# Attention mixing with keys-values as 32-column weights and the queries as the moving side

**Profiler page.** The page is one execution under the profiler, slowest core; times in us unless marked ns, Lnnn a source line. Parts: engine busy times, 40 slices in busy tenths (PEclk is TensorE's granted clock), DMA queues, the critical chain, the costliest instruction groups (busy, mean ns, idle before and its releaser), DMA issues.

```text
span 931.6 us, 14312 instructions
## 1 busy us (share of the span) xinstructions
PE 810.3 (87%) x5212; PEld 526.9 (57%) x5212; DVE 648.6 (70%) x1299; ACT 491.1 (53%) x783; POOL 392.9 (42%) x376
## 2 busy tenths in 40 slices
PE   5788989998989988889997865879898899889996
PEld 5644544544445444444443422769797787777874
DVE  4859768878788787887787795877676735444442
ACT  0766767776677775776565543334343443233322
POOL 1036448774667755785344443235252430000000
PEclk9569999999999999999998996999997999999999
DMA  5000000000000000000000000100000000000000
GB/s 125 0 1 1 1 1 1 1 1 1 0 1 1 1 25 1 1 1 1 1 1 12 26 1 0 33 1 1 1 1 1 1 6 1 17 22 13 14 13 25
DMA packets 9410, 8.33 MB, mean 9 GB/s; under 512 B 4979, under 2 KB 7587, under 8 KB 9343
## 3 DMA queue, kind: packets, MB, share of 16 engines
q1 hardware_dynamic: 5887, 6.51, 2.5%
q10 hardware_dynamic: 3456, 0.93, 0.7%
HBM read 5.04 MB, written 2.30 MB: 8 GB/s over the span
## 4 chain that ended last, share of the span: by engine, by line
PE 54%; DVE 18%; issue 10%; POOL 9%; ACT 7%; DMA 1%; ACTq 0%; POOLq 0%; DVEq 0%
PE p_y L815 19%; PE bank L1755 14%; PE bank L1773 5%; POOL ringB L381 4%; DVE ringA L641 3%; ACT geluf L463 3%; PE bank L1861 3%; PE p_l L781 3%; POOL ringA L381 3%; PE bank L1797 2%; DVE ringB L641 2%; DMA y<-in_L_tok_cw 1%; PE bank L1667 1%; DVE bstA L684 1%; PE bank L1799 1%
## 5 line engine op out<-in xcount | busy, mean ns | idle before, releaser
L815 PE MATMUL p_y<-ringA,wT 128*128 128x500 f16 (+1 forms) x1095 | 255.8, 379 | 16.6 <-ACT y L487 8.8
L381 POOL CAST ringA<-geluf 128x1000 f16<-128x1000 f32 x114 | 156.2, 1372 | 87.1 <-ACT geluf L463 45.3
L815 PEld LDWEIGHTS p_y<-ringA,wT 128*128 128x128 f16 x1095 | 100.7, 98 | 131.5 <-issue 21.1
L641 DVE TENSOR_TENSOR ringA<-geluf,ringA 128x1000 f16<-128x1000 f32 x114 | 148.1, 1301 | 19.0 <-POOL ringA L381 18.3
L487 ACT COPY y<-p_y 128x500 f32<-128x500 f32 (+1 forms) x204 | 110.4, 542 | 92.1 <-PE p_y L815 91.7
L815 PE MATMUL p_y<-ringB,wT 128*128 128x500 f16 (+1 forms) x621 | 141.8, 372 | 7.2 <-DVE ringB L641 3.1
L463 ACT ACTIVATE geluf<-p_l,coef 128x1000 f32<-128x1000 f32 x96 | 113.8, 1186 | 27.8 <-DVE ringA L641 21.8
L463 ACT ACTIVATE geluf<-y,coef 128x1000 f32<-128x1000 f32 (+1 forms) x84 | 100.9, 1201 | 50.6 <-DVE ringB L641 24.4
L684 DVE BATCH_NORM_STATS2 bstA<-y 128x6 f32<-128x500 f32 (+2 forms) x124 | 80.3, 648 | 48.8 <-ACT y L487 47.6
L381 POOL CAST ringB<-geluf 128x1000 f16<-128x1000 f32 x62 | 87.1, 1405 | 59.6 <-ACT geluf L463 47.5
L815 PEld LDWEIGHTS p_y<-ringB,wT 128*128 128x128 f16 x621 | 57.7, 99 | 74.3 <-issue 12.9
(11 more groups left out here) (347 smaller groups left out, 1243.3 us busy)
## 6 DMA issues: line engine op xcount, KB each, us to landing
y<-in_x SPq DMA_DIRECT2D x2, 844.4 KB
out<-fcn SPq DMA_DIRECT2D x4, 281.2 KB
out<-fcn SPq DMA_DIRECT2D x3, 279.0 KB
y<-in_L_tok_cw ACTq DMA_DIRECT2D x4, 192.0 KB, 7.7
fcn<-in_L_ffn_w_fc SPq DMA_DIRECT2D x1, 576.0 KB, 4.0
front<-in_L_ffn_w_proj SPq DMA_DIRECT2D x1, 384.0 KB, 3.5
front<-in_L_attn_W_qkv SPq DMA_DIRECT2D x1, 288.0 KB, 3.0
front<-in_L_ffn_w_proj SPq DMA_DIRECT2D x1, 192.0 KB, 3.8
```

Source lines behind the costliest of these rows:

```text
L381: pool.tensor_copy(ring_rows(u, 0, 2, first_row(u)), split_ap(geluf, u)).then_inc(hi_done, 1)
L641: v.tensor_tensor(ring_rows(u, 1, 2, first_row(u)), split_ap(geluf, u), ring_rows(u, 0, 2, first_row(u)), ALU.subtract).then_inc(lo_done, 1)
L815: last = pe.matmul(o, lhs, rhs, start=(m == 0), stop=(m == len(ops) - 1))
```

**Timings so far.**

- median of 3 runs: 932.87 us (928.59 to 933.04)
- the profiled execution: 933.37 us, span 931.6 us
- PE (TensorE matmul): 810.3 us busy (87%)
- DVE (VectorE): 648.6 us busy (70%)
- ACT (ScalarE): 491.1 us busy (53%)
- POOL (GpSimd): 392.9 us busy (42%)
- chain that ended last: PE 54%, DVE 18%, issue 10%, POOL 9%, ACT 7%
- TensorE's granted clock: 0.947 of full speed on average

**Reference program.**

```python
q1 = softmax_kernel_features(q, proj_mat, is_query=True)    # exp features, 44 per head
k1 = softmax_kernel_features(k, proj_mat, is_query=False)
kv = jnp.einsum('bhnm,bhnd->bhmd', k1, v)
ksum = jnp.sum(k1, axis=2)
z = 1.0 / jnp.einsum('bhnm,bhm->bhn', q1, ksum)
out = jnp.einsum('bhnm,bhmd->bhnd', q1, kv) * z[..., None]  # the "mixing"
out = jnp.transpose(out, (0, 2, 1, 3)).reshape(B, N, C)
return out @ W_proj + b_proj
```

**Modification.** The keys-values become the weights: `kvm[:, 0]` holds, for each head pair, 32 columns of values (2 heads x 16 channels), `kvm[:, 1]` the key sums repeated over the same 32 columns. The queries of a half, 375 tokens, move. Head pair g writes partitions 32·(g mod 4) and following, so the result stands with channels on partitions, as the projection wants it, and so do the denominators, one for each channel and token. VectorE takes reciprocals of 64 x 375 and 128 x 375 denominators per half and multiplies. The transposes on TensorE and the copies on ScalarE are gone. The mixing is done at steps 0 and 3 instead of at steps 0 to 5. `kvm` has no second copy for the next batch any more, and the padding of `atT[1]` is set later.

```diff
-    kvmask = sb("kvmask", [2 * M, GR, 2 * VW])
-    kvm = sb("kvm", [2 * M, 2, GR, 2 * VW])
+    kvmask = sb("kvmask", [2 * M, 2])
+    kvm = sb("kvm", [2 * M, 2, GR, 2 * HD])
...
-    MIXED, MIXED_T, PROJ, FORWARD = (0, 1), 4, (5, 6), (2, 3)
+    MIXED, SUMS, SECOND, PROJ, FORWARD = 0, 1, 4, (5, 6), (2, 3)
...
# GpSimd, in its last loop
+                if r == 1 and b == B:
+                    kv_mm.wait(pool, B - 2, R)
+                    q_eps.wait(pool, 0, units(b, r)[-1] + 1)
+                    pool.memset(atT[1][E1:C, :, :], 0.0).then_inc(padded, 1)
...
# ScalarE, mix_step
-            if b < B and 0 <= s - 1 < R:
-                r = s - 1
-                mixed_turned_mm.wait(act, b, r + 1)
-                attn_out_mm.wait(act, b, r - 1)
-                S.copy(atT[0][:, r % 2, :], bank[0:C, MIXED_T, 0:P]).then_inc(mixed_turned_kept.sem, 1)
-                S.copy(atT[1][0:E1, r % 2, :], bank[0:E1, MIXED_T, 128:128 + P]).then_inc(mixed_turned_kept.sem, 1)
...
# VectorE, weights
-            if b >= 2:
-                mixed_mm.wait(v, b - 2, R)
-            v.tensor_tensor(kvm[:, b % 2, :, :], kvt[:, b % 2, :].rearrange("p (g c) -> p g c", g=GR), kvmask[:, :, :], ALU.mult).then_inc(kvm_kept.sem, 1)
+            mixed1_mm.wait(v, b - 1, 2)
+            for k, (at_, step_) in enumerate(((0, 1), (HD, 0))):
+                last = v.tensor_tensor(kvm[:, k, :, :].rearrange("p g (a d) -> p g a d", a=2), buf(kvt, 2 * M, [[2 * VW, GR], [VW, 2], [step_, HD]], off=b % 2 * HEADS * VW + at_),
+                                       buf(kvmask, 2 * M, [[0, GR], [1, 2], [0, HD]]), ALU.mult)
+            last.then_inc(kvm_kept.sem, 1)
...
# VectorE, mix_step
-            if b < B and s < R:
-                r = s
-                mixed_mm.wait(v, b, r + 1)
-                mixed_turned_mm.wait(v, b, r - 1)
-                o = bank[0:P, MIXED[r % 2], 0:HEADS * VW].rearrange("p (h c) -> p h c", c=VW)
-                link(v, v.reciprocal(zr[:, r % 2, :], o[:, :, HD]))
-                v.tensor_tensor(at[:, r % 2, :].rearrange("p (h d) -> p h d", d=HD), o[:, :, 0:HD],
-                                buf(zr, P, [[1, HEADS], [0, HD]], off=r % 2 * HEADS), ALU.mult).then_inc(mixed_kept.sem, 1)
+            if b < B and s in (0, 3):
+                half = s // 3
+                sum1_mm.wait(v, b, half + 1)
+                v.reciprocal(share[0:E1, 1, :], bank[0:E1, SECOND, 0:HALF]).then_inc(share1_kept.sem, 1)
             for f, work in ahead(b, s):
                 forward(f, work)
             if b >= 1 and s == 0:
                 norm2(b - 1, 1)
+            if b < B and s in (0, 3):
+                sum0_mm.wait(v, b, half + 1)
+                link(v, v.reciprocal(share[:, 0, :], bank[:, SUMS, 0:HALF]))
+                mixed0_mm.wait(v, b, half + 1)
+                attn_out_mm.wait(v, b - 1, 3 * half + 3)
+                v.tensor_tensor(atT[0][:, half, :], bank[:, MIXED, 0:HALF], share[:, 0, :], ALU.mult)
+                mixed1_mm.wait(v, b, half + 1)
+                v.tensor_tensor(atT[1][0:E1, half, :], bank[0:E1, SECOND, 0:HALF], share[0:E1, 1, :], ALU.mult).then_inc(mixed_kept.sem, 1)
...
# TensorE, mix_step
-            if b < B and s < R:
-                r = s
-                if r == 0:
+            if b < B and s in (0, 3):
+                half = s // 3
+                if half == 0:
                     kvm_kept.wait(pe, b, 1)
-                    q_eps.wait(pe, b, 12)
...
-                mixed_kept.wait(pe, b, r - 1)
-                for g in range(GR):
-                    last = pe.matmul(bank[0:P, MIXED[r % 2], g * 2 * VW:(g + 1) * 2 * VW], q1T(b, g, r * P, P), kvm[:, b % 2, g, :], start=True, stop=True)
-                last.then_inc(mixed_mm.sem, 1)
+                q_eps.wait(pe, b, 6 * half + 6)
+                mixed_kept.wait(pe, b, half)
+
+                def mix(k, g, to):
+
+                    j = g % 4
+                    return pe.matmul(bank[32 * j:32 * j + 32, to, 0:HALF], kvm[:, k, g, :], q1T(b, g, half * HALF, HALF), start=True, stop=True)
+
+                for g in (4, 5):
+                    last = mix(1, g, SECOND)
+                last.then_inc(sum1_mm.sem, 1)
+                for g in (2, 3, 0, 1):
+                    last = mix(1, g, SUMS)
+                last.then_inc(sum0_mm.sem, 1)
+                for g in (2, 3, 0, 1):
+                    last = mix(0, g, MIXED)
+                last.then_inc(mixed0_mm.sem, 1)
+                share1_kept.wait(pe, b, half + 1)
+                for g in (4, 5):
+                    last = mix(0, g, SECOND)
+                last.then_inc(mixed1_mm.sem, 1)
             for f, work in ahead(b, s):
                 forward(f, work)
-            if b < B and 0 <= s - 1 < R:
-                r = s - 1
-                mixed_kept.wait(pe, b, r + 1)
-                mixed_turned_kept.wait(pe, b, 2 * r)
-                pe.transpose(bank[0:C, MIXED_T, 0:P], at[:, r % 2, 0:C], ident[0:P, 0:P])
-                pe.transpose(bank[0:E1, MIXED_T, 128:128 + P], at[:, r % 2, C:E], ident[0:P, 0:P]).then_inc(mixed_turned_mm.sem, 1)
...
-                mixed_turned_kept.wait(pe, b, 2 * r + 2)
+                mixed_kept.wait(pe, b, r // 3 + 1)
                 attn_out_kept.wait(pe, b, r if b == 0 or (b == 1 and r == 0) else r - 1)
-                mm(bank[0:P, proj_bank(b, r), 0:E], [(atT[k][:, r % 2, :], wpr[k][:, :]) for k in range(2)], attn_out_mm)
+                mm(bank[0:P, proj_bank(b, r), 0:E], [(atT[k][:, r // 3, r % 3 * P:(r % 3 + 1) * P], wpr[k][:, :]) for k in range(2)], attn_out_mm)
```

More of the change, by code:

```diff
@@ L896, in transformer @@
     used["front"] = spent
-    t1 = in_front(R * P).bitcast(F16).rearrange("p (b n) -> p b n", b=2)
-    sq = in_front(4 * E)[0:P, :].rearrange("p (b n) -> p b n", b=2)
+    t1_row, sq_row = in_front(R * P), in_front(4 * E)
+    t1 = t1_row.bitcast(F16).rearrange("p (b n) -> p b n", b=2)
+    sq = sq_row[0:P, :].rearrange("p (b n) -> p b n", b=2)
+    share = t1_row.rearrange("p (k n) -> p k n", k=2)
     w1all = in_front(2 * HID)
@@ L915, in transformer @@
     wpr = [in_y5(E), in_y5(E)]
-    atT1 = in_y5(2 * P).rearrange("p (s t) -> p s t", s=2)
     mask, most = in_small(2), in_small(4)
@@ L941, in transformer @@
     factor = sb("factor", [C, B])
-    zr = sb("zr", [P, 2, HEADS])
     shared = sb("shared", [C, 2 * R * FE])
@@ L952, in later @@
         return shared[:, spot[0] - words:spot[0]]
-    at = later(2 * E)[0:P, :].rearrange("p (s e) -> p s e", s=2)
-    atT = [later(2 * P).rearrange("p (s t) -> p s t", s=2), atT1]
+    atT = [r.rearrange("p (h t) -> p h t", h=2) for r in (sq_row[:, 0:R * P], later(R * P))]
     kvt = later(2 * HEADS * VW)[0:2 * M, :].rearrange("p (b n) -> p b n", b=2)
@@ L980, in transformer @@
     k_exp, kv_mm, kv_kept, kvm_kept = T("k_exp", 6), T("kv_mm", 6), T("kv_kept", 1), T("kvm_kept", 1)
-    mixed_mm, mixed_kept, mixed_turned_mm, mixed_turned_kept = T("mixed_mm", 6), T("mixed_kept", 6), T("mixed_turned_mm", 6), T("mixed_turned_kept", 12)
+    sum1_mm, sum0_mm, mixed0_mm, mixed1_mm = T("sum1_mm", 2), T("sum0_mm", 2), T("mixed0_mm", 2), T("mixed1_mm", 2)
+    share1_kept, mixed_kept, padded = T("share1_kept", 2), T("mixed_kept", 2), sem("padded")
     attn_out_mm, attn_out_kept = T("attn_out_mm", 6), T("attn_out_kept", 6)
@@ L987, in transformer @@
     stored, w0_doubled = [sem("stored0"), sem("stored1")], sem("w0_doubled")
-    MADE_SETUP, MADE_ROWS, MADE_ALL = 14, 16, 22
+    MADE_SETUP, MADE_ROWS, MADE_ALL = 14, 16, 21
     FOLDED = ((0, 0, 512, 0), (1, 0, 416, 512), (3, 0, 352, 3 * E + FE), (2, 0, 176, 3 * E + FA), (2, 176, 176, 3 * E + FE + FA))
@@ L1161, in late_constants @@
         pool.wait_ge(tower["emb_done"], B)
-        m = kvmask[:, :, :].rearrange("p g (a v) -> p g a v", a=2)
-        step(pool.memset(kvmask[:, :, :], 1.0))
+        step(pool.memset(kvmask[:, :], 1.0))
         settle(pool)
-        step(pool.affine_select(out=m, in_=m, compare_op=ALU.is_ge, fill=0.0, base=0,
-                                pattern=[[0, GR], [-M, 2], [0, VW]], channel_multiplier=1))
+        step(pool.affine_select(out=kvmask[:, :], in_=kvmask[:, :], compare_op=ALU.is_ge, fill=0.0, base=0, pattern=[[-M, 2]], channel_multiplier=1))
         settle(pool)
-        step(pool.affine_select(out=m, in_=m, compare_op=ALU.is_ge, fill=0.0, base=M - 1,
-                                pattern=[[0, GR], [M, 2], [0, VW]], channel_multiplier=-1))
+        step(pool.affine_select(out=kvmask[:, :], in_=kvmask[:, :], compare_op=ALU.is_ge, fill=0.0, base=M - 1, pattern=[[M, 2]], channel_multiplier=-1))
         settle(pool)
         step(pool.memset(wpr[1][E1:C, :], 0.0))
-        step(pool.memset(atT[1][E1:C, :, :], 0.0))
         step(pool.memset(w0T[1][E1:C, 1, :], 0.0))
@@ L1192, in gpsimd @@
                     late_constants(pool)
+                if r == 1 and b == B:
+                    kv_mm.wait(pool, B - 2, R)
+                    q_eps.wait(pool, 0, units(b, r)[-1] + 1)
```

(16 more changed lines are left out.)

**Estimate beforehand.** The prediction took TensorE to set the pace around the change. Added matmuls 37 us plus VectorE backlog 3 us minus 32 us leaving the path gave +8 us: 941 us, 8 times in 10 within 924 to 961; slower 0.55.

**Outcome.** New time over old: 1.0211, so slower.

The changed kernel took 950.82 us (median; 948.24 to 955.85) against 932.79 us: ratio 1.0211, 95% interval 1.0153 to 1.0268. It is slower by about 18 us; the interval lies wholly above 1 and spans 1.02, the mark from which the prediction's "slower" counts. The profiled execution took 953.33 us with a span of 951.6 us.

What follows compares the result with a forecast made beforehand.

Steps and rivals of the forecast that it cites:

- The reciprocals' length: VectorE's reciprocals grow from 12 to 375 columns: about 2.3 us each, two a half, beside two products of 0.55 us.
- The backlog on VectorE: VectorE's backlog delays the additions that free banks for the feed-forward: about 1 us a batch in three batches, 3 us.
- TensorE's wait for the first reciprocal: Before a half's last mixing matmuls: the first reciprocal, about 2.3 us, nearly fills TensorE's 2.6 us.
- Overlap of column tiles: New mixing matmuls: a second pass overlaps only the next tile's first; 14 passes, 4.6 us a half, 37 us added.
- What leaves the path: Old mixing matmuls, 27.1 us, plus transposes of about 21 steps at 0.25 us leave TensorE's path: 32 us.
- case without any overlap of tiles: New mixing matmuls on different column tiles do not overlap at all: the kernel would take 963 us.

**Why the prediction was right, and which terms were off.**

The main cause of the slower time is the pair of VectorE reciprocals over 375 columns, 2.50 and 2.45 us, one behind the other in every half. With both replaced by copies of the same shape the kernel took 934.8 us, level with the kernel before (ratio 1.0017, interval 0.9978 to 1.0056), instead of 950.8 us (ratio 1.0211).

- **The reciprocals' length** was forecast right in kind and nearly in size: 2.3 us from the 52 ns that nine more columns cost, 2.5 us measured. The forecast went by the columns alone, and 64 and 128 rows took nearly the same (2.50 and 2.45 us).
- **The backlog on VectorE** was named, but sized at 1 us a batch in three batches, 3 us in all. In the profile it is 4 us a batch at step 0, where the first half of a batch is mixed, 12 us in all. From the first mixing matmul to the end of the three tiles of `out` (the feed-forward's output matmuls) it took 11.1 us instead of 7.2, because the third tile needs a bank that VectorE frees only after the second layer norm, the second reciprocal and two products. This term was too small by a factor of four.
- **TensorE's wait for the first reciprocal** was forecast as nearly hidden by 2.6 us of other passes. Those passes took 1.3 us, so it waited 1.34 us in each of 8 halves.
- **These two waits lie side by side.** Taking away TensorE's wait alone (a PSUM bank of its own for the last matmuls) gave 950.3 us; taking away the second reciprocal alone gave 951.9 us. Only the first reciprocal, which stands at the head of both, brings something by itself: 939.0 us with it as a copy. At step 0 this is plain addition. Through TensorE: 0.8 + 2.5 + 0.8 + 6.1 = 10.2 us; through VectorE 11.1 us. Shortening either one leaves the other. In both runs without a gain the clock also fell further, to 0.88 and 0.90 on average against 0.94 from 740 us on, and took back part of what was saved. No run moved the reciprocals to another place in VectorE's order, so what their place adds to their length stays open.
- **Overlap of column tiles** was the wrong step. The prediction let starts keep their order, so that a second pass overlaps only the next tile's first: 14 passes of 0.33 us in turn, 4.6 us a half. Measured with nothing to wait for: 24 passes in 2.65 us. Each column tile went through its own passes while the others went through theirs: four passes started together four times, then two together four times, 0.32 us apart, since two tiles have 8 passes each and two have 4. The half still took 4.2 us (2.08 + 1.34 + 0.82), since the wait filled what the overlap saved; that 4.2 came near the forecast 4.6 is luck. The Trainium skill, TensorE: Matmul & The Clock Gate, Part 3, measured 2.38x for three column tiles. The trace agrees that column tiles overlap: 24 passes at 0.33 us one after the other would be 7.9 us, so the gain was 3.0x, with four tiles at work in the first half of the time and two in the second. No run has three tiles alone.
- **What leaves the path** was put at 32 us. With copies for the reciprocals the mixing adds 8 x 2.65 = 21 us, so that kernel should have been 11 us faster than the one before; it came out level. In batch 2, from its first hidden matmul to the next batch's, the kernel before took 39.9 us with 6.9 us of mixing and its transposes on the chain; the kernel with copies had 5.3 us there, 1.6 us less. But the steps taken away had filled waits: 0.8 us for VectorE's last addition before the second transposes and 0.7 us for ScalarE's GELU before `out` now lie open, and hidden matmuls (the feed-forward's first) at the lower clock cost 1.7 us more. The period became 41.4 us.
- **The granted clock** was not in the sum. After longer gaps it fell to 0.50, 1.2 GHz, for stretches of 3.4 and 6.8 us that the kernel before didn't have there (0.98 of 191.6 us against 0.94 of 211.6 us on average). Batch 2 lost 9.5 us; 5.5 of them are three strings of matmuls that ran partly at the lower clock, the other 4 are step 0. With idle matmuls in the gaps, whose results nobody reads, the clock came back to 0.99, the time from the first mixing matmul to the end fell from 202.9 to 199.1 us, and it had been 182.9 us before: so most of the loss stands at full clock. The exact share of the clock stays open, as the idle matmuls delayed some work themselves (an estimated 4 us) and the ratios, 1.0178 (1.0109 to 1.0247) against 1.0211 (1.0153 to 1.0268), don't separate.

The direction was forecast right, and 950.8 us lies within 924 to 961. That the sum came out near (941 us) is partly luck, as its errors lie on both sides: the matmuls were cheaper than thought, the saving on the path smaller, the queue of VectorE and the clock dearer. The forecast's case without any overlap of tiles adds up to 964 us, not 963.

**What to carry to other kernels.**

When a layout change turns a per-token scalar into one spread over channel rows, price the operation that isn't a copy by its columns: 12 columns at 0.23 us became 375 at 2.5 us, twice a half, ahead of the work that others wait for. Work that fills another engine's waits is saved only on paper: read from the chain what stands behind each removed step before counting it. Where two waits run side by side from one source, removing one of them can show nothing, as it did here twice; shorten the source.

**What the runs showed of the hardware.**

- A VectorE reciprocal over 375 float32 columns from PSUM took 2.46 to 2.50 us, with 64 or 128 partitions; from one column at 0.165 us that is 6.2 ns a column. A cast or product of 128 x 375 took 0.54 to 0.55 us.
- Float32 matmuls with 88 x 32 weights on four column tiles ran side by side although all used the same 88 rows: 24 passes of 375 columns in 2.65 us, while passes of one tile followed each other 0.32 us apart. A second pass of one tile didn't hold up the first passes of the others: first passes on four tiles started within 0.02 us, second passes 0.32 us later, and the tiles with most passes (8) set the time.
- The lower clock made waits dearer than their length: with the second reciprocal gone, three `out` tiles that had no wait in them took 7.74 us instead of 6.06.
